# A dense stage of a graph network: its rounds on three engines written out instead of looped

**Profiler page.** One profiled execution on the slowest core, in us unless ns is written; L12 is line 12 of the kernel. 1 busy time (PEld: TensorE's weight loads), 2 busy tenths in 40 slices (PEclk: granted clock), 3 DMA queues, 4 the chain that ended last, 5 costly groups with the idle time before them and its releaser, 6 DMA issues. The chain is left out here.

```text
span 2470.8 us, 36345 instructions
## 1 busy us (share of the span) xinstructions
PE 2103.6 (85%) x8234; PEld 1374.2 (56%) x8234; DVE 2008.9 (81%) x3789; ACT 1416.4 (57%) x2629; POOL 1715.1 (69%) x1586
## 2 busy tenths in 40 slices
PE   5999999999999999999666555499969996888887
PEld 3666666666666666666433333256645664555454
DVE  5988898898898898898588888599969995766665
ACT  4888888888888888888333233145533443222222
POOL 3766776776776776777788888378847773566665
PEclk8999999999999999999866666699989998999988
DMA  3575444444444444444344444222212222111221
GB/s 108 130 136 128 133 134 131 135 133 130 138 129 131 141 129 129 142 127 123 107 128 123 122 126 126 58 49 59 59 42 51 59 59 50 35 47 50 52 54 40
DMA packets 250622, 245.83 MB, mean 99 GB/s; under 512 B 66388, under 2 KB 190105, under 8 KB 250514
## 3 DMA queue, kind: packets, MB, share of 16 engines
q1 hardware_dynamic: 190265, 199.82, 29.0%
q0 software_dynamic: 59200, 44.60, 8.4%
q10 hardware_dynamic: 1048, 0.40, 0.1%
HBM read 84.79 MB, written 160.40 MB: 99 GB/s over the span
## 5 line engine op out<-in xcount | busy, mean ns | idle before, releaser
L713 POOL TENSOR_TENSOR arena<-arena 128x500 f32<-128x500 f32 x300 | 377.3, 1258 | 300.2 <-ACT arena L1213 297.1
L799 POOL DMA_INDIRECT work<-h_rows,h_idx x300 | 399.5, 1332 | 124.2 <-issue 89.4
L1213 ACT ACTIVATE arena<-bank,bias_g 128x500 f32<-128x500 f32 x600 | 375.2, 684 | 7.7 <-PE bank L1455 5.8
L1224 ACT ACTIVATE bank<-bank,bias_i 128x500 f32<-128x500 f32 x300 | 196.9, 656 | 172.5 <-DVE bank L875 172.5
L1572 PE MATMUL bank<-work,Wet 128*128 128x500 f32 x600 | 274.2, 601 | 18.4 <-DVE work L1117 18.4
L1449 PE MATMUL bank<-arena,Whh 128*128 128x500 f32 x600 | 270.2, 586 | 0.0
L875 DVE SCALAR_TENSOR_TENSOR bank<-bank,bias_h,arena 128x500 f32<-128x500 f32 x300 | 222.6, 742 | 53.5 <-issue 41.9
L1451 PE MATMUL bank<-parts,Whh_part 128*128 128x500 f32 x600 | 255.9, 427 | 10.9 <-ACT arena L1213 7.8
L1422 PEld LDWEIGHTS bank<-ident,arena 128*125 128x125 f32 x1200 | 171.6, 190 | 158.8 <-issue 147.3
L1455 PE MATMUL bank<-parts,Whh_part 128*128 128x500 f32 x600 | 239.1, 398 | 19.5 <-DVE parts L895 16.0
L885 DVE SCALAR_TENSOR_TENSOR bank<-arena,bank 128x500 f32<-128x500 f32 x300 | 203.8, 679 | 57.1 <-ACT bank L1224 56.8
(11 more groups left out here) (183 smaller groups left out, 5258.0 us busy)
## 6 DMA issues: line engine op xcount, KB each, us to landing
h_rows<-arena SPq DMA_DIRECT2D x100, 448.0 KB
h_rows<-arena SPq DMA_DIRECT2D x200, 224.0 KB
arena<-in_x SPq DMA_DIRECT2D x100, 224.0 KB
out<-arena SPq DMA_DIRECT2D x100, 224.0 KB
h_rows<-work SPq DMA_DIRECT2D x75, 224.0 KB
work<-slot_type SPq DMA_DIRECT2D x25, 250.0 KB, 4.3
work<-slot_dst SPq DMA_DIRECT2D x24, 250.5 KB, 3.7
x_rows<-work SPq DMA_DIRECT2D x25, 224.0 KB
```

Of the source, the lines that this page charges most:

```text
L713: p.tensor_tensor(Keep[:, s, :], Zg[:, s, :], state_of(t), ALU.mult).then_inc(d_keep[s], 1)
L799: p.indirect_dma_start(HG[:, b, j * D:(j + 1) * D], None, h_rows[t], bass.IndirectOffsetOnAxis(ap=idx[:, i * J + j:i * J + j + 1], axis=0) ...
L1213: a.activation(out_tile[:, s, :], part_bank[:, 0:T], ACT.Sigmoid, bias=bias).then_inc(done[s], 1)
```

**Timings so far.**

| what | us or share |
|---|---|
| median of 3 runs | 2472.88 (2468.26 to 2473.1) |
| the profiled execution's time | 2472.57 |
| its span | 2470.8, 36345 instructions |
| TensorE (PE) busy | 2103.6 (85%), x8234 |
| VectorE (DVE) busy | 2008.9 (81%), x3789 |
| ScalarE (ACT) busy | 1416.4 (57%), x2629 |
| GpSimd (POOL) busy | 1715.1 (69%), x1586 |
| 440 to 640 us, dense stage: PE, DVE, ACT, POOL busy | 193.43, 176.64, 171.03, 140.87 of 200 |
| granted TensorE clock in it | 0.98 |

**Reference program.**

```python
edge_index = jnp.stack([src, dst])
h = jnp.maximum(_layernorm(x, axis=-1), 0.0)
x = x + _L0_gnn_ref(h, edge_index, L0_gnn_W, L0_gnn_a)      # attention over the edges
h = jnp.maximum(_layernorm(x, axis=-1), 0.0)
x = x + _L1_gnn_ref(h, src, dst, edge_type_4, ...)          # three steps of:
...
    t = jnp.einsum('nd,kod->kno', h, W_et) + b_et[:, None, :]
    msg = t[etypes, src]
    a = jax.ops.segment_sum(msg, dst, num_segments=n_nodes)
    h = _gru_cell(a, h, W_ih, b_ih, W_hh, b_hh)
gate = jax.nn.sigmoid(jnp.concatenate([h, features], axis=1) @ i_w.T + i_b)
return gate * (h @ j_w.T + j_b)
```

**Change tried.**

`rounds` gets a switch, and without it writes out every round with a constant number. SyncE's program keeps the loop; those of VectorE (from round -3), ScalarE (-2) and TensorE (-1) don't.

```diff
-def rounds(eng, body, first, n):
-
+def rounds(eng, body, first, n, looped=False):
+
+    if not looped:
+        for r in range(first, n + 6):
+            body(r, r % LANES)
+        return
 
     steady = (n - LANES) // LANES
     for r in range(first, LANES):
...
-            rounds(sp, dense_round, -2, NT)
+            rounds(sp, dense_round, -2, NT, looped=True)
```

**Forecast.** The prediction put VectorE's ten loop turns on the dense stage's path: nine at 37.4 us plus the first at 5.72, together 43.1 us off, less a few microseconds' allowance, giving 2431 us, 8 times in 10 between 2422 and 2443.

**Outcome.** Run time went down by 1.6%.

| | us |
|---|---|
| before, median of 5 runs | 2473.05 (2468.26 to 2475.83) |
| after, median of 5 runs | 2434.19 (2429.28 to 2435.22) |
| ratio of after to before | 0.9842, 95% interval 0.9828 to 0.9855 |
| the profiled execution's time after, and its span | 2434.19 and 2432.4 |

The change makes the kernel 1.6% faster, 38.9 us by the medians.

The account below looks back on a forecast made before the run.

Parts of the forecast that it names:

- The ten gaps and their price: Dense stage, VectorE: ten gaps, one per backward jump of eleven passes, 41.9 us in all, lie on the path.
- Whose gaps they are: Dense stage: VectorE stands 4.03 us at a turn, holding ScalarE; the change removes all ten turns on the written-out engines.
- TensorE has no slack to win the gaps back: Dense stage: TensorE has no slack in rounds without a turn to win back the time of VectorE's gaps.
- The allowance for SyncE's loop and the longer stream: Dense stage: a few microseconds for a turn of SyncE, no longer hidden, and for the longer instruction stream.
- The sum: Dense stage: nine turns cost 37.4 us and the first 5.72 us, together 43.1 us.
- The way to end slower: Dense stage: three engines stand for new code; 4.03 us in every fourth round costs 89 us, giving 2519 us; slower 0.04.

**Why the prediction was right, and what it had not seen.**

**The ten gaps and their price.** The prediction took the gain from ten waits of 4.0 to 5.7 us on VectorE, one at each jump back of its loop, 41.9 us in all, and called them critical. That held. The dense stage ends 44.5 us earlier with the three engines written out, and 72 of its rounds, with nine of the turns, take 800.92 instead of 837.61 us.

**Whose gaps they are.** The prediction left ScalarE's and TensorE's turns open and credited the change to all three. With VectorE alone written out the kernel took 2433.65 us, with the other two alone 2476.73 us against 2474.3 for the kernel before: all of the gain is VectorE's.

**The main cause.** It is not the loop as such but where its code lies. In the kernel before, each jump back of VectorE finds the code that it jumps to no longer at hand, and the engine stands until it has come again. The trace shows the fetches: instruction code comes in packets of 8 KB on DMA queue 14, and in the kernel written out the programs of the four engines of that queue have 9,949 instructions as built for its 79 packets, some 126 to a packet. After VectorE's last work of a pass, which ends at 487.0 us, one packet starts between 488.9 and 491 us, the first since 480, VectorE starts again at 491.04, and two more follow by 494. With all loops kept and 45 instructions that do nothing put ahead of VectorE's, the kernel took 2430.67 us, all ten gaps were gone, and queue 14 carried 42 packets over the span instead of 93. With 128 such instructions, one packet's worth, it took 2478.76 us and had all ten gaps back, 41.9 us. So a body of 307 instructions, two and a half packets' worth, is kept from pass to pass in one position and lost in the other. That it is lost when it touches four packets' worth and kept at three fits both runs. But where the bounds lie is inferred from the times of the fetches and seen nowhere, and the exact bound was not searched: what is shown is that the position decides, and that 128 instructions bring the loss back.

The Trainium skill, in "Runtime: NRT & Kernel Launch", section Instruction fetch mechanics, has the mechanism: a taken branch whose target is not in the window "forces a DMA fetch of the target page before execution can continue". The trace agrees, with 4.03 us for one such stall on VectorE. The same section states blocks of 16 KiB, a store of 32 KiB with two lines for most engines, and full unrolling as the kernels' preference. Here queue 14 moves 8 KB packets and only queue 8, which had 16 packets with TensorE looped and 51 with it written out, moves 16 KB ones; and a loop moved by 45 instructions did as well as the unrolled code. The measurements decide.

**TensorE has no slack to win the gaps back.** It held: a round without a turn is 11.1 us in the kernel before and after, and nine gaps of 36.2 us together had made the rounds 36.7 us longer, so nothing of them was won back.

**The allowance for SyncE's loop and the longer stream.** The prediction took a few microseconds off for a turn of SyncE no longer hidden and for more code; its 2431 us hold about one of them, as 2472.9 less 43.1 is 2429.8. The range held the result, but the reason was wrong. SyncE's turns show nowhere: of the rounds after, from 204 to 1139 us, one took 12.39 us, as one of before with no turn in it took 12.42, and no other more than 11.44. The longer stream, 1.49 MB of instruction packets (0.84 and 0.65) in place of 1.01, cost the rounds nothing either.

**The sum, and what came off it.** The sum gave the ten turns 43.1 us. They cost 42.4: 36.7 for nine and 5.7 for the first. The other 2.0 of the 44.5 us by which the dense stage ends earlier lie ahead of the first turn, where VectorE reached the same place at 206.60 us before and at 204.61 after, and belong to no turn. What brought the measured gain down to 38.9 is a term that the prediction did not have: behind the dense stage, where the change touches nothing, the trace after is some 6 us longer. That the time came out within 3.2 us of the forecast, with an allowance made for something else, is in that part luck. Of the 6 us, 3.0 lie at the start of the second recurrent step, which took 41.97 instead of 38.97 us, with TensorE's granted clock at 0.67 and 0.80 in two stretches in which it had been 0.86 and 1.00. In the two other kernels that keep the ten gaps (ScalarE and TensorE alone written out, and the loop moved by 128) this start took 40.6 us, and in the four without them 42.0 to 43.1. So part of these 3 us goes with the gaps, and part sets the kernel before apart from all others. For everything behind the dense stage that part is the larger one: from VectorE's last L875 in the dense stage on, the kernel before took 1278.1 us, the two others with gaps 1283.0 and 1283.8, the four without 1284.0 to 1286.6. The profiled execution of before, at 2472.57 us, lies near the median of its runs, so the luck of that one execution need not be the reason; why the kernel before is shorter there is open.

**The way to end slower.** What the prediction feared most, three engines that stand for new code now and then, did not come: 0.4 us of such waits are left on VectorE's L879 in the whole dense stage.

**What to carry to other kernels.**

A gap that only the engine's own instructions end, at a fixed number of rounds, is a loop's turn; count the instruction packets in that stretch, and if they recur with every pass, the body is being fetched again. Then write out only the engine that shows the gap, or shorten or move its body, before writing out everything: 45 idle instructions bought as much here as 9,408 more instructions of straight code. Such a fix by position is brittle, as any edit ahead of the loop moves it, so straight code on the one engine is the safer form of the same gain.

**What the runs showed of the hardware that was not expected.**

- The cost of a jump back depends on position: the same body of 307 instructions cost 4.0 us a turn, nothing when moved by 45 instructions, and 4.0 us again when moved by 128.
- ScalarE's body of 249 instructions turned with no gap; at 489 instructions its code was fetched anew in each pass, and the gaps at the turns were 1.55, 0.47, 0.17 and 0.32 us against VectorE's 4.03. With VectorE written out, that longer body of ScalarE made the kernel 2437.07 us in place of 2433.65.
- TensorE's body never had its code fetched again: queue 8 carried 16 packets over the whole span wherever TensorE looped, and none of them from 240 to 1040 us in the kernel before, though TensorE made its jumps back there too.
- At the start of the second recurrent step, in code that no kernel here changed, TensorE's granted clock in one ten-microsecond stretch (20 us after the first step's last tile) was 0.84 to 0.86 in the three kernels with the ten gaps and 0.67 in the four without. The last of those gaps lies some 800 us earlier; how it bears on that start is open.
